# Fused SSM + LoRA + paged attention kernel: which engines two weight transposes of a projection chunk wait for

**Profile.** How to read it: one execution, slowest core, us unless ns; L and a number is a source line. 1 busy time by engine, 2 the same in 40 slices (tenths; PEclk the granted TensorE clock), 3 DMA queues, 4 the chain that set the end, 5 groups by cost and what they waited for, 6 DMA issues and landing times.

```text
span 1504.5 us, 30988 instructions
## 1 busy us (share of the span) xinstructions
PE 1418.8 (94%) x8757; PEld 1201.9 (80%) x8757; DVE 948.3 (63%) x2727; ACT 898.1 (60%) x2714; POOL 576.2 (38%) x680
## 2 busy tenths in 40 slices
PE   4989998889999989799999999999999998999997
PEld 4855556777777767699999999999999997888865
DVE  6435326777777783388888888888888873333333
ACT  3011125777777773488888888888888884222221
POOL 2100001333233336777767776777777730000000
PEclk9997999999999999899999999999999999999999
DMA  6701653544445436778888888888888883355101
GB/s 175 281 11 57 212 178 128 168 155 154 139 139 168 140 112 203 258 255 285 287 286 289 289 292 284 287 286 281 289 282 286 280 266 113 113 166 178 45 1 56
DMA packets 233320, 296.13 MB, mean 197 GB/s; under 512 B 29146, under 2 KB 170010, under 8 KB 233266
## 3 DMA queue, kind: packets, MB, share of 16 engines
q1 hardware_dynamic: 202066, 190.72, 38.6%
q0 software_dynamic: 31200, 104.73, 21.0%
HBM read 232.39 MB, written 61.95 MB: 196 GB/s over the span
## 4 chain that ended last, share of the span: by engine, by line
PE 74%; ACT 11%; DVE 9%; issue 3%; DMA 1%; SPq 1%; ACTq 0%; DVEq 0%
PE PS L619 63%; PE PS L616 11%; ACT x1T L1155 4%; ACT x1T L1180 4%; DVE stat L1375 3%; ACT M_ L1072 2%; DVE R_ L1372 1%; DVE x1T L1372 1%; ACT R_ L1072 1%; DVE A_ L1372 1%; ACT A_ L1072 1%; DVE A_ L1369 1%; DMA scratch_vn<-M_ 1%; DVE A_ L1654 1%; SPq L300 1%
## 5 line engine op out<-in xcount | busy, mean ns | idle before, releaser
L619 PE MATMUL PS<-R_ 128*128 128x512 f32 (+3 forms) x2952 | 721.3, 389 | 27.1 <-DVE R_ L1372 20.1
L619 PEld LDWEIGHTS PS<-R_ 128*128 128x128 f32 (+2 forms) x2952 | 530.9, 195 | 129.7 <-issue 18.5
L1072 ACT ACTIVATE M_<-PS 128x512 f32<-128x512 f32 (+2 forms) x490 | 270.8, 554 | 177.9 <-PE PS L616 102.1
L616 PE MATMUL PS<-cst,M_ 128*128 128x128 f32 x1632 | 253.1, 278 | 29.8 <-DVE A_ L1654 21.4
L616 PEld LDWEIGHTS PS<-cst,M_ 128*128 128x128 f32 x1632 | 200.6, 143 | 69.3 <-issue 34.2
L549 POOL TENSOR_TENSOR x1T<-x1T 128x512 f32<-128x512 f32 x80 | 102.8, 1285 | 383.7 <-DVE x1T L1372 383.7
L571 POOL DMA_INDIRECT A_<-scratch_kT,idc x212 | 207.4, 978 | 61.5 <-issue 53.3
L619 PE MATMUL PS<-M_ 128*128 128x128 f32 (+1 forms) x1408 | 227.1, 305 | 0.4 <-ACT M_ L1072 0.4
L1372 DVE TENSOR_TENSOR R_<-A_,R_ 128x288 fp32r<-128x288 f32 (+2 forms) x312 | 172.0, 552 | 78.4 <-ACT R_ L1072 78.1
L1694 DVE CUSTOM_DVE_ANT_0 M_<-PS,M_ 128x544 f32<-128x544 f32 x256 | 184.3, 720 | 37.6 <-issue 30.3
L1072 ACT ACTIVATE R_<-A_ 128x288 fp32r<-128x288 f32 (+2 forms) x312 | 157.9, 512 | 76.6 <-PE PS L619 61.7
(11 more groups left out here) (106 smaller groups left out, 1123.7 us busy)
## 6 DMA issues: line engine op xcount, KB each, us to landing
A_<-scratch_kT SPq DMA_DIRECT2D x300, 128.0 KB
scratch_qT<-M_ SPq DMA_DIRECT2D x32, 512.0 KB, 3.0
M_<-scratch_qT SPq DMA_DIRECT2D x32, 512.0 KB
scratch_oT<-M_ SPq DMA_DIRECT2D x30, 512.0 KB
A_<-scratch_oT SPq DMA_DIRECT2D x8, 1920.0 KB, 10.6
A_<-scratch_kpad POOLq DMA_DIRECT2D x4, 2048.0 KB, 12.9
M_<-in_L_cond_k_cache SPq DMA_DIRECT2D x8, 1024.0 KB, 6.8
scratch_kT<-A_ SPq DMA_DIRECT2D x8, 1024.0 KB, 5.0
```

Source lines behind the costliest of these rows:

```text
L616: return nc.tensor.transpose(o, i, cst[0:rows, C_ID:C_ID + rows])
L619: return nc.tensor.matmul(o, l, r, start=start, stop=stop)
L1072: return nc.scalar.activation(o, i, ACT.Copy)
```

**Old kernel.**

- time, median of 3 runs: 1507.1 us (1505.33 to 1508.32)
- profiled execution: time / span: 1506.36 us / 1504.5 us
- PE (TensorE) busy: 1418.8 us, 94%
- DVE (VectorE) busy: 948.3 us, 63%
- ACT (ScalarE) busy: 898.1 us, 60%
- POOL (GpSimd) busy: 576.2 us, 38%
- mean granted TensorE clock: 0.968

**Task.**

```python
def _L1_cond_ref(x, Wq, Wk, Wv, Wo, q_norm_w, k_norm_w, k_cache, v_cache, block_table, cache_seqlens):
    q = jnp.einsum('bsd,ed->bse', x, Wq).reshape(bsz, seqlen, HQ, D)
    k = jnp.einsum('bsd,ed->bse', x, Wk).reshape(bsz, seqlen, HK, D)
    v = jnp.einsum('bsd,ed->bse', x, Wv).reshape(bsz, seqlen, HK, D)
    q = _rmsnorm(q, q_norm_w)
    k = _rmsnorm(k, k_norm_w)
    q = _rope(q, pos)
    k = _rope(k, pos)
    ...                                   # attention over the paged cache and k, v
    return jnp.einsum('bse,de->bsd', o, Wo)
...
x = x + _L0_ffn_ref(_L0_cond_ref(x, ...), ...)
x = x + _L1_ffn_ref(_L1_cond_ref(x, ...), ...)
```

**Patch.** For chunks 1 to 8, which follow a chunk that turned Wo blocks, the block turned in tile 0 (bank 4) waits for `wj_act` to reach `base` and no longer for `wj_dve`; the block turned in tile 1 (bank 5) waits for `wj_dve` to reach `base` and no longer for `wj_act`. All other blocks keep both waits.

```diff
--- before.py
+++ after.py
@@ -786,6 +786,7 @@
                     pe.wait_ge(slot_in[par], landed)
                 if act is not None:
                     pe.wait_ge(wj_act, act)
+                if dve is not None:
                     pe.wait_ge(wj_dve, dve)
                 for k in range(4):
                     last = tp(bank(4 + j % 2, P, k * P), raw(par, k, j))
@@ -843,8 +844,14 @@
                     if not known or 0 <= s - 3 < NROT:
                         turn(s - 3, (t + 1) % 2, known and s < 5)
                     if t < 4 and not (known and c == NCH - 1):
-                        b = base + max(0, t - 1)
-                        weight_job(next_slot(c)[1], t, next_slot(c)[2], b, b)
+                        after_wo = not known or 1 <= c <= 8
+                        if t == 0 and after_wo:
+                            weight_job(next_slot(c)[1], t, next_slot(c)[2], act=base)
+                        elif t == 1 and after_wo:
+                            weight_job(next_slot(c)[1], t, next_slot(c)[2], dve=base)
+                        else:
+                            b = base + max(0, t - 1)
+                            weight_job(next_slot(c)[1], t, next_slot(c)[2], b, b)
                     if t >= 4 and (not known or c < 8):
                         b = (3, 4, 5, 5)[t - 4]
                         weight_job(0, t - 4, c * 16 + 288, base + b, base + (4 if t == 6 else b))
```

**Outcome.** The edit saved 0.81% of the run time.

| | before | after |
|---|---|---|
| time, median | 1507.1 us (5 runs, 1504.72 to 1508.32) | 1494.55 us (5 runs, 1492.15 to 1497.02) |
| ratio, 95% interval | | 0.9919 [0.9904, 0.9934] |
| profiled execution: time / span | 1506.36 / 1504.5 us | 1492.4 / 1490.6 us |
| PE busy | 1418.8 us, 94% | 1411.0 us, 95% |
| mean granted TensorE clock | 0.968 | 0.979 |

The change makes the kernel 12.55 us faster.

The account below looks back on a forecast made before the run. The prediction took the elementwise chain over ScalarE and VectorE to bound the projections, not TensorE. Removing 8 boundary hold-ups of 1.67 us gives 13.4 us, hence 1494.0 us, between 1491.0 and 1497.5 us.

Parts of the forecast that it names:

- The chain of elementwise work over ScalarE and VectorE sets the pace, TensorE does not: In the projections, ScalarE and VectorE work sets 4.06 us between tiles' square roots; TensorE holds it up only at chunk boundaries.
- Of the idle time and the slow products only what held the chain counts: At 8 chunk starts, of 2.66 us idle and slow products behind, only the chain's extra 1.67 us is gained.
- The wait moved to tile 1 is already over: At tile 1, behind twelve more products, VectorE's copy (over at 404.54) should long be done, so no new wait comes.
- The sum: Over the starts of chunks 1 to 8, 8 x 1.67 = 13.4 us gained, perhaps slightly less from small slips.
- The stages behind only shift: Stages after the projections were claimed only to shift, with no size of their own given.
- The way to a slower time that the prediction named: Short TensorE waits slow products in two more tiles per chunk: 5.2 us more, 1512.3 us; chance of slower 0.01.

**Why the prediction was right.**

**The main cause.** At the start of chunks 1 to 8 TensorE idled 2.66 to 2.73 us for VectorE's copy out of a PSUM bank that its next block does not touch. Its granted clock then fell to 0.50 within the next twelve products, which took 4.59 us instead of 2.99. So the tile's result came late for the chain of elementwise work: ScalarE waited for these products 8 times, 17.1 us in all, and the chain's step there was 5.73 us instead of 4.06. The change takes the wait away, TensorE stays at full clock, ScalarE no longer waits for it, and that step is 4.06 to 4.55 us. The kernel takes 1494.55 us instead of 1507.1, ratio 0.9919 [0.9904, 0.9934].

**The chain of elementwise work over ScalarE and VectorE sets the pace, TensorE does not: right about TensorE, incomplete about the chain.** With one product more in each of 80 tiles, about 20 us more of TensorE work, the kernel took 1495.81 us, 1.3 us more than with the change alone. With half of GpSimd's addition left out the kernel took 1459.04 us and the mean step fell from 4.05 to 3.57 us, so that addition is in the chain too. It enters through a small VectorE operation on 4 columns, behind which the square root comes. Where it starts during GpSimd's addition, in 78 of 80 tiles, it ends 0.02 to 0.04 us behind that addition, after 0.87 us at one place read; where no addition runs it takes 0.17 us. The forecast did not suffer from this, because the change leaves the addition as it is. The page "SBUF — State Buffer" of the Trainium skill, section "SBUF: two separate sides", says that VectorE and GpSimd share one pair of ports: a GpSimd operation, or a VectorE one in a 2-port mode or with two inputs in SBUF, holds it for its whole length, and the other is blocked. The trace agrees with such a hold, by the 78 ends above; which mode the VectorE operation ran in, no run here shows.

**Of the idle time and the slow products only what held the chain counts, 1.67 us at each of 8 boundaries: right in size, and most of the hold-up is the slow products'.** With the wait kept and ten throwaway products put before it to fill the idle time, the block started as late as before, but the clock stayed at 1.00, the products behind took 3.01 us, and ScalarE's waits for products fell from 17.1 to 4.4 us; the kernel took 1496.87 us, ratio to the kernel before 0.991 [0.9885, 0.9935], which is the whole gain. Had the wait itself held the chain, this kernel would have stayed near 1507 us. The chain had slack about as long as the wait, and none for the 1.6 us (4.59 - 2.99) behind it. The page "TensorE: Matmul & The Clock Gate" of the Trainium skill, section "Part 1: The HAM clock gate", calls the throttled clock the default that activity releases. The rows agree, with 0.50 behind the 2.66 us of idle time, 1.00 again after the products that follow, and 1.00 throughout where the same stretch was filled with products.

**The wait moved to tile 1 is already over: right.** Strictly, tile 1 had this wait for VectorE before as well, so nothing was moved there. VectorE's copy ended at 397.83 and tile 1's transposes began at 399.15, without idle time before them. With only tile 0's wait changed the ratio to the kernel before was 0.9917 [0.9885, 0.9949], with only tile 1's 1.0001 [0.9983, 1.0018]: the second half of the change does nothing that can be measured.

**The sum, 8 boundaries times 5.73 - 4.06 = 1.67 us, 13.4 us: slightly high.** From the first to the last square root the stage lost 332.4 - 320.3 = 12.1 us. The term taken too large is the step that comes back: not 4.06 us at all eight boundaries, but 4.06, 4.22, 4.55, 4.21, 4.34, 4.21, 4.32 and 4.06 us, together 1.5 us more. The six longer ones are at the starts of chunks 2 to 7, the chunks of the hardware loop. They are in the kernel with the wait kept and filled too (4.35 us where the change has 4.34), so they belong neither to the wait nor to the clock. At that boundary a rotation of VectorE starts with 0.48 us of idle time before it instead of 0.19, about as much as the step is longer; the kernel before has this as well. What causes it was not tried.

**The stages behind only shift: right.** Attention's scalings span 612.1 us before and 612.0 us after. **The way to a slower time that the prediction named**, that many short waits bring the slow pace to more tiles, did not happen: TensorE now makes 70 waits of at most 0.7 us for GpSimd instead of 22, 19.1 us in all, and the granted clock of the stage is 1.00.

**What to carry to other kernels.**

A block that goes into one of two alternating PSUM buffers should wait only for the engine that empties that buffer; a wait for the counts of both engines makes it wait for the newer copy as well. Price a TensorE wait by the tile it delays on the chain that sets the pace, and add what the products behind the idle time take at the lower clock: here 2.66 us of idle time was free, and the 1.6 us of slow products behind it cost nearly all of the 12.55 us. To tell the two apart, keep the wait and fill it with harmless products. A short operation that often ends together with another engine's long one can be a sign that the long one belongs to the chain.

**What the runs showed of the hardware.**

Behind an idle time of 2.66 to 2.73 us on TensorE, which had been busy before, the granted clock dropped to 0.50 in the products that followed, at all 8 boundaries, and the idle stretch itself still reads 1.00; the twelve products behind it took 4.58 or 4.59 us. On both sides of the idle time stand transposes: at the boundary read closely, 3.98 us pass from the end of one set of products (401.09) to the start of the next (405.07), with eight transposes in them. No run here tells the idle time from the time without products. Waits of up to 0.7 us, 70 times, left it at 1.00.

VectorE's operation on 128x4 elements, 0.17 us by itself, is shown with 0.87 us while GpSimd adds 128x512 elements in 1.28 us, and ends with it. Through this a GpSimd addition set the pace of the stage though no wait by semaphore for it ended any VectorE or ScalarE idle time there: halving it took 35.5 us off the kernel (1494.55 to 1459.04 us).
